# Keys split with three heads through an fp32 copy, natural context by DMA transpose, new instruction orders in an attention and feed-forward kernel

## The edit

Natural keys: one head straight from PSUM and three through `kn_part` (384 columns instead of 256); GpSimd makes the low part of two of the three, VectorE that of the third, on a semaphore of its own. Natural context: no load and no split any more; four DMA transposes of `ct_hi` and `ct_lo` on the sync engine's queue write `cx_hi` and `cx_lo`; the two for the last six batches wait for the split of `ct_b` and are issued ahead of the codes. The order of the loads and the order of each engine's work are drawn anew.

```diff
@@ -113,7 +113,6 @@
         q_sq_lo = sb("q_sq_lo", [P, 512], F16)
         k_sq = sb("k_sq", [P, HG, T + 1], F32)
         kn = sb("kn", [P, 2, 512], F32)
-        kn_part = sb("kn_part", [P, 2, 256], F32)
         prob = sb("prob", [P, 2, 512], F32)
         pn = sb("pn", [P, 2, 512], F32)
         kss = sb("kss", [P, 4, HG], F32)
...
@@ -144,9 +143,10 @@
 
 
         x_in = [sem(f"x_in{i}") for i in range(2)]
-        W_NAMES = ("ct_a", "wk0", "wq0", "wk1", "wq1", "wk2", "wq2", "wk3", "wq3", "cx_a", "ct_b", "cx_b",
+        W_NAMES = ("ct_a", "wk0", "wq0", "wk1", "wq1", "wk2", "wq2", "wk3", "wq3", "ct_b",
                    "wv", "wo0", "wo1")
         w_in = {n: sem(f"{n}_in") for n in W_NAMES}
+        cx_in = {n: sem(f"{n}_in") for n in ("cx_a", "cx_b")}
         gains_in, codes_in = sem("gains_in"), sem("codes_in")
         scales_in = [sem(f"scales{c}_in") for c in range(CH)]
         out_done = sem("out_done")
...
@@ -193,9 +194,7 @@
                   split_of("wk3", wk_f, wk_hi, wk_lo, slice(1536, 2048), S_W),
                   split_of("wq2", wq_f, wq_hi, wq_lo, slice(1024, 1536), S_W),
                   split_of("wq3", wq_f, wq_hi, wq_lo, slice(1536, 2048), S_W),
-                  split_of("cx_a", cx_f, cx_hi, cx_lo, slice(0, 2 * CD), S_C),
-                  split_of("ct_b", ct_f, ct_hi, ct_lo, slice(2 * T, B * T), S_C),
-                  split_of("cx_b", cx_f, cx_hi, cx_lo, slice(2 * CD, B * CD), S_C)]
+                  split_of("ct_b", ct_f, ct_hi, ct_lo, slice(2 * T, B * T), S_C)]
         order = {piece[0]: n for n, piece in enumerate(splits)}
 
         GPSIMD_LOWS = ("wk3", "wq2")
...
@@ -225,7 +224,7 @@
             return kn[:, t % 2, :].bitcast(F16).rearrange("p (w n) -> p w n", w=2)
 
         def k_full(t):
-            return kn_part[:, t % 2, :]
+            return kn_part[:, t % 2, 0:384]
 
         def wait_turned(eng, t):
             if t >= DMA_KEYS:
...
@@ -270,8 +269,8 @@
         def last_tile(half):
             return max(u for u, x in enumerate(TILES) if x[1] == half)
 
-        CHUNK_SLOT = (6, 23, 33)
-        PIECE_SLOT = ((11, 12, 14, 15, 17, 18, 20, 21, 23, 24, 26, 27), (29, 30, 31, 31, 32, 32, 33, 33, 34, 34, 35, 35))
+        CHUNK_SLOT = (9, 23, 33)
+        PIECE_SLOT = ((14, 15, 16, 17, 18, 19, 20, 22, 23, 25, 26, 27), (29, 30, 31, 31, 32, 32, 33, 33, 34, 34, 35, 35))
 
         def chunk_at(s):
 
...
@@ -310,9 +309,11 @@
             def load_ct(a, b):
                 load("ct_b" if a else "ct_a", ct_f[:, T * a:T * b], ctx_t[:, T * a:T * b])
 
-            def load_cx(a, b):
-                load("cx_b" if a else "cx_a", part(cx_f[:, CD * a:], (b - a) * CD, (b - a, CD)),
-                     ctx.rearrange("(b t) c -> t b c", t=T)[:, a:b, :])
+            def turn_ctx(n, a, b):
+                sp.wait_ge(lo_done["ct_b" if a else "ct_a"], 1)
+                src, dst = ((ct_hi, cx_hi), (ct_lo, cx_lo))[n]
+                sp.dma_start_transpose(dst[:, CD * a:CD * b].rearrange("p (b c) -> p b c", c=CD),
+                                       src[:, T * a:T * b]).then_inc(cx_in["cx_b" if a else "cx_a"], 16)
 
             def load_x():
                 sp.dma_start(x_sb[:, 2:B, :], x_v[:, 2:B, :]).then_inc(x_in[1], 16)
@@ -327,19 +328,21 @@
             load_ct(0, 2)
             load_wk(0)
             load_wk(1)
+            load_wq(0)
             load_wk(2)
-            load_wq(0)
+            load_wq(3)
             load_wq(1)
             load_wk(3)
             load_wq(2)
+            load_wo(0)
+            turn_ctx(0, 0, 2)
+            load_wv()
             load_x()
-            load_wo(0)
-            load_wv()
+            turn_ctx(1, 0, 2)
             load_ct(2, B)
-            load_wq(3)
-            load_cx(2, B)
             load_wo(1)
-            load_cx(0, 2)
+            turn_ctx(0, 2, B)
+            turn_ctx(1, 2, B)
 
             for g in range(NG):
                 sp.wait_ge(lo_done[f"wk{g}"], 1)
@@ -348,6 +351,7 @@
             def turn_keys(t):
                 sp.wait_ge(k_normed, t + 1)
                 sp.wait_ge(k_part_lo, t + 1 - DMA_KEYS)
+                sp.wait_ge(k_dve_lo, t + 1 - DMA_KEYS)
                 sp.wait_ge(scores, t - NK + 1)
                 sp.dma_start_transpose(
                     k_ring[:, t % NK, :, :].rearrange("p w (h n) -> p (w h) n", h=HG),
...
@@ -414,6 +418,11 @@
                 nc.gpsimd.tensor_tensor(k_rstd[:, t % 4, :], kss[:, t % 4, :], mhalf[:, 0:HG],
                                         ALU.pow).then_inc(k_rstd_done, 1)
 
+            def keys_part_low(t):
+                pool.wait_ge(k_part_hi, t + 1 - DMA_KEYS)
+                nc.gpsimd.tensor_tensor(k_nat(t)[:, 1, 128:384], k_full(t)[:, 0:256], k_nat(t)[:, 0, 128:384],
+                                        ALU.subtract).then_inc(k_part_lo, 1)
+
             def query_root(t):
                 pool.wait_ge(q_meansq, t + 1)
                 nc.gpsimd.tensor_tensor(q_rstd[:, t % 4, :], qms[:, t % 4, :], mhalf[:, 0:HG],
...
@@ -570,7 +585,7 @@
 
             def keys_part_high(t):
                 act.wait_ge(kn_hi, t + 1 - DMA_KEYS)
-                nc.scalar.activation(k_nat(t)[:, 0, 256:512], k_full(t), ACT.Copy).then_inc(k_part_hi, 1)
+                nc.scalar.activation(k_nat(t)[:, 0, 128:512], k_full(t), ACT.Copy).then_inc(k_part_hi, 1)
 
             def square_keys(t):
                 act.wait_ge(k_proj, t + 1)
...
@@ -814,15 +825,17 @@
                 dve.wait_ge(k_rstd_done, t + 1)
                 wait_turned(dve, t - 2)
                 need(dve, k_part_lo, t - DMA_KEYS - 1)
-                for out_v, h in ((heads(k_nat(t)[:, 0, :])[:, 0:2, :], slice(0, 2)),
-                                 (k_full(t).rearrange("p (h n) -> p h n", h=2), slice(2, 4))):
+                direct, full = slice(0, 1), slice(1, HG)
+                for out_v, h in ((heads(k_nat(t)[:, 0, :])[:, direct, :], direct),
+                                 (k_full(t).rearrange("p (h n) -> p h n", h=3), full)):
                     ins = nc.vector.tensor_tensor(out_v, heads(k_bank(t)[:, :])[:, h, :],
-                                                  k_rstd[:, t % 4, h].unsqueeze(2).broadcast_to([P, 2, D]), ALU.mult)
+                                                  k_rstd[:, t % 4, h].unsqueeze(2).broadcast_to([P, h.stop - h.start, D]),
+                                                  ALU.mult)
                 ins.then_inc(kn_hi, 1)
 
             def keys_natural_low(t):
                 dve.wait_ge(kn_hi, t + 1 - DMA_KEYS)
-                for i in range(2):
+                for i in range(1):
                     h = slice(D * i, D * i + D)
                     ins = nc.vector.scalar_tensor_tensor(out=k_nat(t)[:, 1, h], in0=k_bank(t)[:, h],
                                                          scalar=k_rstd[:, t % 4, i:i + 1],
@@ -831,8 +844,8 @@
 
             def keys_part_low(t):
                 dve.wait_ge(k_part_hi, t + 1 - DMA_KEYS)
-                nc.vector.tensor_tensor(k_nat(t)[:, 1, 256:512], k_full(t), k_nat(t)[:, 0, 256:512],
-                                        ALU.subtract).then_inc(k_part_lo, 1)
+                nc.vector.tensor_tensor(k_nat(t)[:, 1, 384:512], k_full(t)[:, 256:384], k_nat(t)[:, 0, 384:512],
+                                        ALU.subtract).then_inc(k_dve_lo, 1)
 
             def row_tops(t):
                 dve.wait_ge(scores, t + 1)
...
 
+            ln_moments(0)
             split("ct_a")
-            ln_moments(0)
             ln_means(0)
-            gain()
+            split("wk0")
             ln_variances(0)
-            split("wk0")
             split("wk1")
             ln_norm_tile(0)
             ln_norm_tile(1)
-            split("wk2")
             sum_keys(0)
             split("wq0")
             ln_low(0)
+            split("wk2")
             sum_keys(1)
+            gain()
             normalise_keys(0)
             split("wq1")
             sum_keys(2)
+            queries_low(0)
...
+            negate_tops(4)
+            sum_keys(7)
             queries_low(5)
-            negate_tops(4)
-            mix_low(0)
-            sum_keys(7)
-            keys_low(5)
+            mix_low(1)
             split("ct_b")
+            keys_natural_high(7)
+            row_sums(4)
+            keys_natural_low(7)
             ln_low(3)
             keys_part_low(6)
-            keys_natural_high(7)
             query_means(5)
-            row_sums(4)
-            keys_natural_low(7)
+            weights_low(3)
+            mix_low(2)
             row_tops(5)
+            sum_keys(8)
+            negate_tops(5)
             queries_low(6)
-            weights_low(2)
-            negate_tops(5)
             keys_part_low(7)
-            sum_keys(8)
             ln_low(4)
-            mix_low(1)
+            query_means(6)
+            keys_natural_high(8)
+            keys_natural_low(8)
+            weights_low(4)
+            row_tops(6)
+            mix_low(3)
+            row_sums(5)
```

(256 more changed lines are left out.)

211 lines of the change are left out of this document (84 added, 127 removed).

## The program it belongs to

```python
def block(x, ctx):                       # cut to what matters
    q = rmsnorm(heads(layernorm(x) @ Wq), gq)
    k = rmsnorm(heads(ctx @ Wk), gk)
    v = heads(ctx @ Wv)
    x = x + merge(softmax(q @ k.T / sqrt(128)) @ v) @ Wo
    y = layernorm(x)
    g, u = y @ dequant(Wg).T, y @ dequant(Wu).T
    return x + (gelu_tanh(g) * u) @ dequant(Wd).T
```

## The kernel as it stood

| | before |
|---|---|
| median of 3 runs | 337.15 us (336.55 to 337.99) |
| profiled execution: time, span | 338.87 us, 337.0 us |
| TensorE (PE) busy | 314.2 us, 93% of the span |
| VectorE (DVE) busy | 272.7 us, 81% |
| ScalarE (ACT) busy | 222.2 us, 66% |
| GpSimd (POOL) busy | 216.6 us, 64% |
| granted TensorE clock, mean | 0.999 |
| first matmul starts | 9.51 us |
| codes issued by the sync engine | 32.00 us |
| low part of the context's last six batches (`ct_lo`, 768 columns) on DVE | 49.34 us, 0.94 us long |
| first key transpose (tile 6) issued | 51.09 us |
| key transpose `k_ring<-kn`, x26, median from issue to landing | 3.1 us |

### One profiled run, no edit

One profiled execution on the slowest core, in us unless ns is written; L12 is line 12 of the kernel. 1 busy time (PEld: TensorE's weight loads), 2 busy tenths in 40 slices (PEclk: granted clock), 3 DMA queues, 4 the chain that ended last, 5 costly groups with the idle time before them and its releaser, 6 DMA issues.

```text
span 337.0 us, 8291 instructions
## 1 busy us (share of the span) xinstructions
PE 314.2 (93%) x2972; PEld 229.7 (68%) x2972; DVE 272.7 (81%) x630; ACT 222.2 (66%) x559; POOL 216.6 (64%) x219
## 2 busy tenths in 40 slices
PE   0878998989999999998899999999999999999995
PEld 0467876768888888887688966566665556665554
DVE  1999999999999999999999898983478557743353
ACT  3798998898999999998799985133424233323221
POOL 1499987888798988897879877566045807550000
PEclk9999999999999999999999999999999999999999
DMA  6993704231454333333333300000000000000011
GB/s 169 394 393 90 329 2 110 43 72 37 77 78 85 74 81 64 76 70 81 62 81 65 64 2 0 0 3 0 3 0 2 0 0 2 0 2 0 0 64 62
DMA packets 37415, 23.07 MB, mean 68 GB/s; under 512 B 29184, under 2 KB 34432, under 8 KB 37120
## 3 DMA queue, kind: packets, MB, share of 16 engines
q1 hardware_dynamic: 36816, 22.29, 25.7%
q10 hardware_dynamic: 560, 0.26, 0.3%
HBM read 14.68 MB, written 1.05 MB: 47 GB/s over the span
## 4 chain that ended last, share of the span: by engine, by line
PE 53%; DVE 25%; issue 9%; POOL 5%; ACT 4%; DMA 3%; ACTq 0%; DVEq 0%; POOLq 0%
PE bank L1203 17%; PE bank L1205 16%; PE bank L1204 16%; DVE q_ring L862 3%; DVE kss L870 3%; DVE u_ring L879 2%; DVE bank L840 2%; DVE kn L827 2%; DMA gains<-gk 2%; DVE kn_part L819 2%; PE bank L1251 2%; DVE kn L819 1%; DVE kn L834 1%; POOL ffn L442 1%; DMA k_ring<-kn 1%
## 5 line engine op out<-in xcount | busy, mean ns | idle before, releaser
L442 POOL TENSOR_TENSOR ffn<-stage,sc_hi 128x512 f16<-128x512 f16 (+1 forms) x30 | 32.3, 1097 | 38.5 <-DVE stage L940 38.5
L561 ACT ACTIVATE prob<-bank,neg_top,q_rstd 128x128 f32<-128x128 f32 x128 | 56.8, 463 | 0.1
L613 ACT ACTIVATE prob<-bank 128x512 f32<-128x512 f32 x32 | 19.1, 596 | 53.4 <-PE bank L1205 53.4
L962 DVE SCALAR_TENSOR_TENSOR bank<-bank,prob 128x512 f32<-128x512 f32 x32 | 22.3, 697 | 34.0 <-ACT prob L613 34.0
L1203 PE MATMUL bank<-xt_hi,ffn 128*128 128x512 f16 x128 | 48.5, 379 | 0.0
L1204 PE MATMUL bank<-xt_lo,ffn 128*128 128x512 f16 x128 | 48.5, 379 | 0.0
L1205 PE MATMUL bank<-xt_hi,ffn 128*128 128x512 f16 x128 | 48.5, 379 | 0.0
L1203 PE MATMUL bank<-xt_hi,wq_hi 128*128 128x128 f16 x256 | 44.7, 219 | 1.6 <-DVE wq_lo L794 0.8
L414 POOL TENSOR_TENSOR k_rstd<-kss,mhalf 128x4 f32<-128x4 f32 x32 | 32.6, 1020 | 20.1 <-DVE kss L870 19.8
L1204 PE MATMUL bank<-xt_lo,wq_hi 128*128 128x128 f16 x256 | 44.7, 219 | 0.0
L1205 PE MATMUL bank<-xt_hi,wq_lo 128*128 128x128 f16 x256 | 44.6, 219 | 0.0
(11 more groups left out here) (119 smaller groups left out, 987.5 us busy)
## 6 DMA issues: line engine op xcount, KB each, us to landing
stage<-packed SPq DMA_DIRECT2D x1, 3072.0 KB, 11.1
stage<-scales SPq DMA_DIRECT2D x64, 48.0 KB, 2.1
stage<-wq SPq DMA_DIRECT2D x4, 512.0 KB, 9.1
stage<-wo SPq DMA_DIRECT2D x2, 1024.0 KB, 11.8
stage<-wk SPq DMA_DIRECT2D x4, 256.0 KB, 5.8
stage<-wv_t SPq DMA_DIRECT2D x1, 1024.0 KB, 11.5
out<-x_sb SPq DMA_DIRECT2D x8, 128.0 KB, 1.8
x_sb<-x SPq DMA_DIRECT2D x1, 768.0 KB, 10.2
```

The costliest lines, as they stand in the source:

```text
L442: ins = nc.gpsimd.tensor_tensor(dst[:, :, k], mags[:, :, k], sc[:, k].unsqueeze(1).broadcast_to([P, 2, b - a]), ALU.mult)
L561: ins = nc.scalar.activation(prob[:, t % 2, h], S_BANK[t % 2][:, h], ACT.Exp, scale=q_rstd[:, t % 4, i:i + 1], bias=neg_top[:, t % 4, i:i ...
L613: nc.scalar.activation(prob[:, u % 2, :], bank[GATE[u % 2]][:, :], ACT.Gelu_apprx_tanh, scale=1.0 / (S_F * S_X)).then_inc(gelued, 1)
L962: nc.vector.scalar_tensor_tensor(out=up[:, :], in0=up[:, :], scalar=S_I / (S_F * S_X), in1=prob[:, u % 2, :], op0=ALU.mult, op1=ALU.mult). ...
```

## A guess before measuring

From 20 to 185 us VectorE was taken as nearly gapless and TensorE's idle time as capping gains there at 7 us. Terms -2 - 2.5 - 0.5 + 6.5 = +1.5 us gave 338.7 us, 80% range 330.5 to 344.5.

## Timing with the edit

Run time went up by 3.8%.

The changed kernel takes 350.28 us (median, 348.9 to 350.71) where the kernel before took 337.3 us on the same chip: the ratio is 1.0376 (95% interval 1.0347 to 1.0405), 3.8% slower. The forecast was 338.7 us with a range up to 344.5 us.

The account below looks back on a forecast made before the run.

Parts of the forecast that it names:

- this step: Sync queue before tile 8: late codes hold the first key transpose to about 64 us; VectorE stalls some 8 us, net +6.5 us.
- idle time that was there before: TensorE at the stall before tile 8: 1.5 us of the stall replaces idle time TensorE already had.
- The gains: Head, tiles up to 108 us and tiles after: savings of -2, -2.5 and -0.5 us, -5 us in all.
- The head: Start of kernel: VectorE's 3.0 us wait for the gains moves back, Wq comes a place earlier; about -2 us.
- a further -2.5 us up to 108 us: Tiles up to 108 us: low-part work and context splits leave VectorE, TensorE then limits; -2.5 us.
- From tile 12 on the forecast was -0.5 us: After 108 us: GpSimd gets a 256-column subtraction of about 0.55 us and comes close to the slot's length; -0.5 us.
- The other side of the forecast: At the codes: transposes do not wait or ready work fills the stall; about 332 us, chance of over 0.5% faster 0.38.

## Looking back

### Why the change made the kernel slower, and where the forecast went wrong

**Main cause: the place of the codes in the queue of the sync engine.** In the changed kernel the 3 MB of codes are issued at 52.75 us, behind two context transposes that wait for VectorE's low part of the context, and the first key transpose (tile 6) follows at 53.27 us. The codes landed at 64.6 us and the transpose at 65.9 us. VectorE needs it landed before it may overwrite the key buffer, and TensorE needs it for the scores of tile 6: VectorE stood still for 10.4 us from 55.5 us on, TensorE for 9.4 us. Issued ahead of the two context transposes, with nothing else changed, the codes left at 22.07 us, VectorE waited 1.1 us at that place, and the ratio to the kernel before fell from 1.0376 to 1.0061, so this one place was worth 10.6 us, give or take 1.3 us by the two intervals. Codes made late in the kernel before, which has no context transposes, cost 8.8 us (ratio 1.0261). The Trainium skill, page "DMA: Bandwidth & Descriptors", section on queues, rings and completion order, states that each DMA engine consumes the descriptors of a ring in ring order; the traces agree, as the transpose issued 0.52 us after the codes landed 12.6 us after its issue and 1.3 us after they did, while a key transpose took a median of 3.1 us from issue to landing in the kernel before. How much of that is order in the queue and how much is DMA engines shared with the codes, the runs do not separate.

**The forecast saw this step and sized it too low: +6.5 us for what measured 10.6.** It put VectorE's low part of the context near 48 us, the landing of the first key transpose near 64 us and VectorE's arrival near 56 us. The low part ended at 49.9 us, the issue of the two context transposes ahead of the codes took 2.5 us more, and the trace has the release at 65.9 us and the arrival at 55.5 us: 10.4 us instead of 8. The forecast then took off 1.5 us for idle time that was there before, and left out that the pause lowers TensorE's clock. The granted clock was 0.50 (1.2 GHz) from 61.2 to 71.4 us, and only then 1.00 (2.4 GHz) again; TensorE had done nothing for 9.4 us when it started again at 65.94 us, so it worked 5.5 us at half clock, which by an estimate from these figures is up to 2.8 us of work lost. With late codes in the kernel before, a wait of 6.0 us on VectorE and 4.9 us on TensorE cost 8.8 us of time, 2.8 us more than the longer of the waits; how much of it is the slow clock and how much the refilling of the pipeline was not separated. The Trainium skill, page "TensorE: Matmul & The Clock Gate", part 1, states that an idle array is gated down to 1.2 GHz and has to earn 2.4 GHz again; the rows of this stretch agree.

**The gains were forecast at -5 us, and without the pause the kernel was still 0.6% slower.** This is the second step that failed, and the larger part of the miss: with the codes early the ratio was 1.0061 (1.0037 to 1.0085), some 2 us slower (1.4 us by the quotient of the medians), where -5 us had been expected. It failed in the loop and not ahead of it.
- Ahead of the loop the gains came. The head was forecast at -2 us, and the first low part of the queries started at 16.38 us instead of 19.16 us in the change, and at 15.47 us in the kernel with only the codes moved. VectorE's 3.0 us wait for the gains is gone. With a further -2.5 us up to 108 us, 4.5 us were forecast; in the kernel with only the codes moved tile 12, at 86 us, was 4.8 us ahead of the kernel before.
- From tile 12 on the forecast was -0.5 us, on the reasoning that VectorE is relieved and that GpSimd comes near the slot's length. A slot (one tile's turn in the loop) grew from 5.49 to 5.68 us, which takes back 3.3 us of those 4.8 by tile 29. VectorE was not relieved there: in 17 slots it was busy 94.8 us instead of 93.2.
- The new split itself does not do that. Put into the kernel before with its old orders, it shortened a slot to 5.45 us with all low parts on VectorE and to 5.36 us with GpSimd's share, where GpSimd was as full as in the change and TensorE idled 0.35 us in 108.9. The times of those two kernels were 0.9992 and 0.9978 of the kernel before, both equal to it within their intervals.
- So the long slots belong to the new orders and what was drawn anew with them. In the traces they go with longer VectorE instructions: its low part of 128 columns took 532 ns in the mean in the loop of the change and 311 ns with the same split in the old orders, where one in 17 ran into GpSimd's low part of the keys; in the change 15 in 17 did. All of VectorE's work in 17 slots was 7.7 us more than there, and the slots 5.5 us longer. Giving GpSimd's low part back to VectorE in the new orders, with the codes early, won 0.6% (0.4% by the quotient of the medians) and brought the slots only to 5.62 us; there four other VectorE instructions met a subtraction of GpSimd and took 1.05 us each, 0.40 us in the old orders. The runs do not say which move in the orders does it, and no run shows that the long instructions are the cause.

With the codes early and the low part on VectorE the time was 0.9999 of that of the kernel before. That is a balance and not a return to it: tile 12 was 4.0 us ahead, and slots 0.13 us longer than before took 2.1 us of that back by tile 29.

**The other side of the forecast**, transposes that do not wait for the codes, or a stall taken up by ready work, did not occur: from 58 to 66 us TensorE was busy 0.06 us.

### What to carry to other kernels

A new wait in a queue that issues in program order delays all that stands behind it: before a small DMA is put ahead of a large load, ask when its operand is ready, and which latency-bound transfer then ends up behind the large load. Ask also which engines need that transfer; here two did. A pause can cost more than its length (here 8.8 us of time for waits of 6.0 us on VectorE and 4.9 us on TensorE, which then worked at half clock until about 5.6 us after its restart). Work moved between engines should first be timed in the old orders: here the same split made the slots 0.13 us shorter in the old ones and 0.19 us longer in the new. And where an engine is relieved, add up its busy time over the same slots, since each of its instructions may take longer: here VectorE had 14 instructions fewer and 1.6 us more work.

### What the runs showed of the hardware

A subtraction of 256 columns on GpSimd, sources in SBUF, took 0.67 us and not the 0.55 us of the estimate from half of a 512 column one. VectorE's subtraction of 128 columns with both sources in SBUF ranged from 0.28 to 0.84 us in the kernel after (median 0.38), while one with a source in PSUM (128 columns, scaled) stayed at 0.32 to 0.35 us. The timeline of both engines at one such place:
```profile
123.53 0.67 POOL L423 TENSOR_TENSOR kn<-ffn,kn 128x256 f16<-128x256 f32 x1
...
123.66 0.69 DVE L847 TENSOR_TENSOR kn<-ffn,kn 128x128 f16<-128x128 f32 x1
```
The two low parts of one tile met, and VectorE's ended only after GpSimd's. The Trainium skill, page "SBUF — State Buffer", section "Who interferes with whom", states that a VectorE instruction with two inputs in SBUF contends with a GpSimd instruction that reads SBUF, and that the later of the two blocks; the rows agree. How often the two meet depends on the orders: over 17 slots of the loop VectorE's instruction took more than 0.3 us 15 times in the change and once with the same pair of instructions in the old orders, a difference of 3.8 us of VectorE's time.
